# A four-stage transformer kernel: three blocks become one, with named waits between the stages

## The chip, the cores and the metric

The kernel runs on the 8 cores of one Trainium2 chip. Each core runs the same program on its own inputs; the cores exchange nothing. The metric is the device time of the slowest core, in microseconds, of one execution.

Engine names in the profile: PE is TensorE (matmuls), PEld its weight loads, DVE is VectorE, ACT is ScalarE, POOL is GpSimd, SP is the engine whose queue issues all DMAs here.

## The reference: four residual layers

`x` has shape (2, 1024, 256). Four layers are applied, each on a layer norm of `x` and added to it:

```python
x = x + linear_attention(_layernorm(x), ...)   # Q, K relu, V, U silu; KV = K^T V per head of 16; O = Q KV
x = x + ffn(_layernorm(x), ...)                # 256 -> 704: silu(gate) * up -> 256
x = x + latent_attention(_layernorm(x), ...)   # 16 heads, latent ranks 192 and 64, causal softmax
x = x + ffn(_layernorm(x), ...)                # the same weights as before
```

The linear attention needs the keys and values of all 1024 tokens of a batch, the latent attention the latents of all tokens. The output of the last two layers is kept for the tokens that a core owns.

## The kernel before, in words

Four cores share a batch. Each core holds all 1024 tokens of its batch as 8 tiles of 128 tokens (`x_res`, `L.tile(t)`), computes the first two layers for all of them, and the last two for its own 2 tiles (`OWN`, tiles 0 and 4). Products are made in two parts, high and low (`_hi`, `_lo`), for precision, so most matmuls come in threes.

The order of the work on each engine is written out by hand; engines meet through semaphores (`then_inc`, `wait_ge`). Each engine executes its instructions in the order written. The program has three blocks (`nc.Block()`), one after the other:

1. `linear_attention` (lines 180 to 663). At its end TensorE runs `project_out(t)` (line 630), VectorE adds the result to `x_res` (line 420), and the layer norm of tiles 0 to 3 for the next stage is made: statistics on VectorE, `inverse_deviation` on GpSimd (lines 165, 167), and then tiles 0 and 1 are normalised by ScalarE (line 539, `xn_done`) and tiles 2 and 3 by VectorE (line 174, `norm.out`). The adds of tiles 4 to 7 are left to the next stage (`add(-1)`, line 902).
2. `ffn` (lines 815 to 1017), in two chunks of 4 tiles. `turn_in(0)` transposes the normalised tiles (8 transposes of 128x128, line 959) into two PSUM banks, `turned[kk]`, one for each half kk of the 256 columns: first the four tiles of kk = 0, then the four of kk = 1. ScalarE copies a bank out as `xt_hi` (line 935), VectorE makes `xt_lo` (line 879), and `gate_up` (line 979) starts when `xt_hi` of kk = 0 is there. The block also starts, on SP's queue, the load of the late latent weights (`load_late_latent_weights`, line 691: `w_dq` and `w_proj`) into `wide`, in the place where the raw feed-forward weights lay while `linear_attention` split them (GpSimd, line 322). At its end: `down(c, FT)` (line 994), and `keep_queries(0)` on VectorE (line 793).
3. `latent_attention_and_ffn` (lines 1146 to 1813). It opens with `turn_xn(0)` on TensorE (line 1625), `multiply_outputs(0)` (line 784), `project(0)` (line 1636), and on VectorE with the adds of tiles 4 to 7 (line 1422), and tile 4's layer norm. From line 1755 on it loops over 16 heads; SP's queue issues 30 DMA transposes of the probabilities (line 1266).

At the end of a block every engine branches, and all five meet at a barrier: each reports to GpSimd, and is released by it into the next block. No engine starts the next stage before the last has ended this one. The names `barrier_..._gather` and `barrier_..._release` stand for it in the rows of the order below. The memory of one stage is given to the next.

Of the kernel before, what the change touches and what calls it, by code (L numbers as in the profile page):

```python
# [5 lines left out]


# [14 lines left out]
P = 128  # L22
# [3 lines left out]
KD = D // P  # L26
# [35 lines left out]
class Layers:  # L62
    pass


def emit(nc, ins, out):
    with ExitStack() as ctx:
# [55 lines left out]

        linear_attention(L)
        L.c_hi = L.sb("c_hi", [P, H // 2, D], F32R)
        L.c_lo = L.sb("c_lo", [P, H // 2, D], F32R)
        L.absorbed = Absorption(L)
        ffn(L)
        latent_attention_and_ffn(L)


# [48 lines left out]
def linear_attention(L):  # L180
    nc, ins = L.nc, L.ins
    with ExitStack() as ctx:
# [65 lines left out]

        block = ctx.enter_context(nc.Block())

        @block.sync
        def _(sp):
            x_rows = ins["x"].rearrange("(t p) d -> p t d", p=P)
# [34 lines left out]

        @block.gpsimd
        def _(pool):  # L290
            nc.gpsimd.memset(L.minus_half[:, :], -0.5).then_inc(consts, 1)
# [55 lines left out]

        @block.vector
        def _(dve):
            def x_statistics(i):  # L350
# [101 lines left out]

        @block.scalar
        def _(act):

# [85 lines left out]

        @block.tensor
        def _(pe):
            def product(dst, terms):
# [115 lines left out]
            for t in range(TPB):  # L660
                if t + 1 < TPB:
                    turn_o(t + 1)
                project_out(t)


# [149 lines left out]
def ffn(L):  # L815
# [4 lines left out]
    with ExitStack() as ctx:  # L820
# [37 lines left out]

        block = ctx.enter_context(nc.Block())

        @block.sync
        def _(sp):
            load_late_latent_weights(L, sp)

        @block.gpsimd
        def _(pool):
# [5 lines left out]
        @block.vector  # L872
        def _(dve):
            dve.wait_ge(L.w_ffn_loaded, 16 * 2)
# [23 lines left out]
            def add(c):  # L898
                for i, t in enumerate(chunks[c]):
                    if c >= 0 and i % 2 == 0:  # L900
                        dve.wait_ge(y_done, (tpc * c + i) // 2 + 1)
                    nc.vector.tensor_tensor(L.tile(t), L.tile(t), y_of(i), ALU.add).then_inc(x_added, 1)
# [24 lines left out]

        @block.scalar
        def _(act):
# [24 lines left out]
        @block.tensor  # L954
        def _(pe):
# [59 lines left out]

            turn_in(0)
            run_chunks(slot, drain)


# [126 lines left out]
def latent_attention_and_ffn(L):  # L1146
    nc = L.nc
    with ExitStack() as ctx:
# [103 lines left out]

        block = ctx.enter_context(nc.Block())

        @block.sync
        def _(sp):
            for h in range(LAST):
# [10 lines left out]

        @block.gpsimd
        def _(pool):  # L1270
            nc.gpsimd.memset(v16[:, :, RKV:RKV + 1], 1.0).then_inc(ones_set, 1)
# [62 lines left out]

        @block.vector
        def _(dve):
            def latents(i):
# [146 lines left out]

        @block.scalar
        def _(act):
            def copy_xt(i):
# [127 lines left out]

        @block.tensor
        def _(pe):
            def turn_xn(i):
# [194 lines left out]
            own_ffn.tensor(pe)  # L1813


def build_program(nc, shapes):
# [55 lines left out]
```

## Time and profile before

| | us |
|---|---|
| three timed runs | 222.88, 223.83, 243.06 |
| median | 223.83 |
| the profiled execution's own time | 222.71 |
| its span, slowest core (core 7) | 221.0 |
| spans of all cores | 217.2 to 221.0 |
| TensorE busy in the span | 205.2 (93%) |
| first crossing, from block 1 to 2 (core 7) | 53.37 to 53.95 |
| second crossing, from block 2 to 3 (core 7) | 105.75 to 106.08 |

The span runs from the first to the last instruction of a core; the execution's own time has 1.7 us around it. A time in a timeline is counted from the span's start. A merged row, such as `x8`, gives the first start, and the length from there to the last end. The end of a row is its start plus its length. The "idle before" in square brackets names what ended the idle time: `PEq L182` and `PEq L820` are the branches with which blocks 1 and 2 end.

### The profile page before, as it was taken

The page shows a single profiled execution, that of the slowest core. Times are in us where ns is not written, and L with a number is a line of the kernel's source. Part 1 is how long each engine was busy: PE and PEld are TensorE (multiplying, and loading weights), DVE is VectorE, ACT ScalarE, POOL GpSimd, SP SyncE. Part 2 cuts the span into 40 slices and gives each one's busy share as a digit, 9 for nine tenths or more (in the row PEclk, how much of TensorE's full clock was granted, in tenths as well). Part 3 has the DMA queues.
Part 4 walks back from the last instruction along what each step waited for, and adds up shares of the span by engine and source line. Part 5 has one row for each costly group of instructions (what it writes and reads, how often), then busy time and mean ns, then how long its engine had stood idle before and what let it go on. Part 6 is the DMA issues. An engine that isn't in the chain of part 4 may idle for free. (4 is left out here: it accounts for less than half of the span.)

```text
span 221.0 us, 4688 instructions; the slowest of 8 cores (217.2 to 221.0 us)
## 1 busy us (share of the span) xinstructions
PE 205.2 (93%) x1723; PEld 176.8 (80%) x1723; DVE 152.6 (69%) x395; ACT 126.7 (57%) x238; POOL 96.7 (44%) x155
## 2 busy tenths in 40 slices
PE   6759999888999999999999998999999998989994
PEld 6548998777788988789686786898788986989893
DVE  2747421896677555757779987999899989854353
ACT  2541756544634342235357579899789997722350
POOL 4317599253001000630175759888786982002000
PEclk9988999999999999999999999999999999999999
DMA  5989677000879200000000009999999999400001
GB/s 146 248 244 202 115 179 165 1 4 1 212 181 262 106 0 3 0 1 0 4 0 0 3 0 167 253 176 149 241 120 259 185 258 208 97 3 1 0 3 47
DMA packets 69144, 23.47 MB, mean 106 GB/s; under 512 B 58752, under 2 KB 69120, under 8 KB 69120
## 3 DMA queue, kind: packets, MB, share of 16 engines
q1 hardware_dynamic: 69120, 23.16, 52.8%
q8 instruction: 14, 0.23, 0.5%
q14 instruction: 10, 0.08, 0.2%
HBM read 11.36 MB, written 0.26 MB: 53 GB/s over the span
## 5 line engine op out<-in xcount | busy, mean ns | idle before, releaser
L1685 PE MATMUL pair<-b_kq 128*128 128x512 f32 x120 | 32.5, 406 | 1.6 <-DVE wide L1407 1.3
L165 POOL TENSOR_TENSOR ln_var_eps<-ln_mv,eps 128x1 f32<-128x1 f32 (+3 forms) x13 | 2.6, 199 | 64.5 <-DVE ln_mv L158 64.4
L1685 PEld LDWEIGHTS pair<-b_kq 128*128 128x128 f32 x120 | 21.1, 189 | 6.1 <-issue 1.8
L1719 PE MATMUL one<-b_v,b_p_hi 128*128 128x65 f16 (+1 forms) x384 | 19.8, 193 | 1.1 <-DVE wide L1415 0.7
L1719 PEld LDWEIGHTS one<-b_v,b_p_hi 128*128 128x128 f16 x384 | 18.1, 97 | 2.4 <-issue 1.1
L1313 POOL TENSOR_TENSOR wide<-wide 128x512 f16<-128x512 f32 x14 | 16.2, 1160 | 7.6 <-ACT wide L1567 6.1
L1719 PE MATMUL one<-b_v,b_p_lo 128*128 128x65 f16 x192 | 19.1, 193 | 0.0
L1407 DVE TENSOR_TENSOR wide<-pair,wide 128x1024 f16<-128x1024 f32 x15 | 18.3, 1221 | 0.8 <-DMA b_p_lo<-wide 0.6
L979 PE MATMUL pair<-f_xt_hi,gu_hi 128*128 128x512 f32 x44 | 17.6, 400 | 0.3 <-ACT f_xt_hi L935 0.3
L942 ACT ACTIVATE f_gate<-pair,gate_s 128x512 f32<-128x512 f32 (+1 forms) x12 | 8.3, 690 | 16.8 <-PE pair L979 16.7
L1719 PEld LDWEIGHTS one<-b_v,b_p_lo 128*128 128x128 f16 x192 | 17.7, 98 | 0.0
L1549 ACT ACTIVATE pair<-pair,b_neg_max 128x1024 f32<-128x1024 f32 x15 | 16.3, 1086 | 2.4 <-DVE b_neg_max L1389 2.3
L979 PE MATMUL pair<-f_xt_hi,gu_lo 128*128 128x512 f32 x44 | 17.4, 396 | 0.0
L1567 ACT ACTIVATE wide<-pair 128x1024 f16<-128x1024 f32 x15 | 15.4, 1025 | 1.9 <-DMA b_p_hi<-wide 1.9
L885 DVE SCALAR_TENSOR_TENSOR f_hid<-pair,up_s,f_gate 128x512 f32<-128x512 f32 (+1 forms) x12 | 9.0, 749 | 9.4 <-ACT f_gate L942 9.4
L945 ACT ACTIVATE f_h_hi<-f_hid 128x512 fp32r<-128x512 f32 (+1 forms) x12 | 7.6, 633 | 12.9 <-DVE f_hid L885 12.9
L1389 DVE CUSTOM_DVE_ANT_0 pair<-pair,mask,b_half_min 128x512 f32<-128x512 f32 x16 | 12.1, 759 | 2.6 <-PE pair L1685 0.4
L994 PE MATMUL one<-dn_hi,f_h_hi 128*128 128x256 f32 x48 | 13.5, 286 | 0.1
L979 PE MATMUL pair<-f_xt_lo,gu_hi 128*128 128x512 f32 x44 | 13.5, 395 | 0.0
L994 PE MATMUL one<-dn_lo,f_h_hi 128*128 128x256 f32 x48 | 13.2, 280 | 0.0
L174 DVE TENSOR_SCALAR ln_xn<-x_res,ln_mv,ln_rstd 128x256 f32<-128x256 f32 x24 | 11.4, 514 | 2.3 <-POOL ln_rstd L167 2.3
L1380 DVE TENSOR_REDUCE b_half_min<-pair 128x1 f32<-128x512 f32 x16 | 11.0, 690 | 2.6 <-PE pair L1685 1.4
(227 smaller groups left out, 604.6 us busy)
## 6 DMA issues: line engine op xcount, KB each, us to landing
wide<-in_w_proj SPq DMA_DIRECT2D x1, 2048.0 KB, 11.3
wide<-in_w_dq_nope_t SPq DMA_DIRECT2D x1, 1152.0 KB, 7.9
x_res<-in_x SPq DMA_DIRECT2D x3, 256.0 KB, 6.2
wide<-in_w_dq_nope_t SPq DMA_DIRECT2D x2, 384.0 KB, 10.3
wide<-in_gate_t SPq DMA_DIRECT2D x2, 320.0 KB, 6.6
wide<-in_up_t SPq DMA_DIRECT2D x2, 320.0 KB, 4.0
wide<-in_down_t SPq DMA_DIRECT2D x1, 640.0 KB, 5.5
w_dk<-in_w_dk_nope_t SPq DMA_DIRECT2D x1, 512.0 KB, 10.2
```

The source lines that it names most:

```text
L174: L.nc.vector.tensor_scalar(L.xn[:, s, :], L.tile(t), L.mv[:, s, 0:1], L.rstd[:, s:s + 1], ALU.subtract, ALU.mult).then_inc(norm.out, 1)
L885: nc.vector.scalar_tensor_tensor(out=hid[rows, t % 2, :], in0=up[rows, :], scalar=L.up_s[rows, t:t + 1], in1=gate[rows, t % 2, :], op0=ALU ...
L979: mm = nc.tensor.matmul(dst, wt[:, kk, w], xt[:, kk, chunk(c)], start=(part == 0 and kk == 0 and n == 0), stop=(part == 1 and kk == KD - 1))
L994: mm = nc.tensor.matmul(y_of(i), h[:, t, i * P:(i + 1) * P], w[:, t, :], start=(t == 0 and n == 0 and i % 2 == 0), stop=(t == FT and n == ...
L1313: nc.gpsimd.tensor_tensor(rows_lo[:, h % 2, columns(0)], probs[:, h % 2, columns(0)], rows_hi[:, h % 2, columns(0)], ALU.subtract).then_in ...
L1380: nc.vector.tensor_reduce(half_min[:, h % 2:h % 2 + 1], s_b[1][h % 2][:, 0, :], AX_X, ALU.min).then_inc(half_min_done, 1)
L1389: nc.vector.tensor_tensor_reduce(out=s, in0=s, in1=L.mask[:, :, :].rearrange("p r n -> p (r n)"), scale=1.0, scalar=half_min[:, h % 2:h % ...
L1407: nc.vector.tensor_tensor(rows_lo[:, h % 2, columns(1)], s_b[1][h % 2].rearrange("p a n -> p (a n)"), rows_hi[:, h % 2, columns(1)], ALU.s ...
L1549: nc.scalar.activation(dst, src, ACT.Exp, scale=-1.0, bias=neg_max[:, h % 2, i:i + 1]).then_inc(exp_done[i], 1)
L1567: nc.scalar.activation(rows_hi[:, h % 2, columns(i)], src, ACT.Copy).then_inc(rows_hi_done[i], 1)
L1685: mm = nc.tensor.matmul(s_b[i][h % 2][:, a, :], q[:, h % 2, own], keys[:, a * CH:(a + 1) * CH], start=(n == 0), stop=(n == len(terms) - 1))
L1719: mm = nc.tensor.matmul(o_b[:, i, 0:v.stop - v.start], pr[:, h % PT, first_block[i] + k, :], v16[:, k, v], start=(k == 0 and n == 0), stop ...
```

## The change

The stage functions no longer open a block. Each returns its five engine programs as a `Stage`, and `emit` opens one block, in which every engine runs its three programs one behind the other. The two inner barriers are gone. In their place stand waits on named semaphores, at the instructions that need something of the stage before:

- SP: the late latent weights wait for `gu_lo_done` at 3 (GpSimd has split the raw weights that lie in their place).
- VectorE: the adds of tiles 4 to 7 in the first feed-forward wait for `out_done`; in the third stage for `y_done` of their tile.
- TensorE: `turn_first` takes the place of `turn_in(0)`. It waits for `ot_lo_done` once, and for each tile's own normalisation, and transposes both halves of a tile before it goes to the next tile. `turn_xn(0)` of the third stage waits for the first feed-forward's `norm.out` and for `m_kept` at 2.
- GpSimd: the memset of ones waits for `y_done` at 4.

The diff, without the places where only `@block.x / def _(e)` became `def x(e)`:

```diff
+Stage = namedtuple("Stage", "sync gpsimd vector scalar tensor")
...
-        linear_attention(L)
+        attention = linear_attention(L)
...
-        ffn(L)
-        latent_attention_and_ffn(L)
+        first_ffn = ffn(L)
+        latent = latent_attention_and_ffn(L)
+
+        block = ctx.enter_context(nc.Block())
+
+        @block.sync
+        def _(sp):
+            attention.sync(sp)
+            first_ffn.sync(sp)
+            latent.sync(sp)
...
+        @block.tensor
+        def _(pe):
+            attention.tensor(pe)
+            first_ffn.tensor(pe)
+            latent.tensor(pe)
...
+        L.attention_weights_used = lambda sp: sp.wait_ge(gu_lo_done, KD + 1)
+        L.attention_out = lambda dve, t: dve.wait_ge(out_done, t + 1)
+        L.attention_turned_free = lambda pe: pe.wait_ge(ot_lo_done, TPB)
+        L.attention_normalised = lambda pe, t: (pe.wait_ge(xn_done, t + 1) if t in pairs[0] else
+                                                pe.wait_ge(norm.out, TPB + t - pairs[1][0] + 1))
+
+        return Stage(sync, gpsimd, vector, scalar, tensor)
...
+            L.attention_weights_used(sp)
             load_late_latent_weights(L, sp)
...
                 for i, t in enumerate(chunks[c]):
-                    if c >= 0 and i % 2 == 0:
+                    if c < 0:
+                        L.attention_out(dve, HALF + i)
+                    elif i % 2 == 0:
                         dve.wait_ge(y_done, (tpc * c + i) // 2 + 1)
                     nc.vector.tensor_tensor(L.tile(t), L.tile(t), y_of(i), ALU.add).then_inc(x_added, 1)
...
+            def turn_first():
+                L.attention_turned_free(pe)
+                for t in range(tpc):
+                    L.attention_normalised(pe, t)
+                    for kk in range(KD):
+                        mm = nc.tensor.transpose(turned[kk][:, t * P:(t + 1) * P], L.xn[:, t, kk * P:(kk + 1) * P],
+                                                 L.ident[:, :])
+                        if t == tpc - 1:
+                            mm.then_inc(xt_done, 1)
...
-            turn_in(0)
+            turn_first()
             run_chunks(slot, drain)
+
+        L.ffn_normalised = lambda pe: pe.wait_ge(norm.out, tpc * ncs)
+        L.ffn_out_done = lambda eng, t: eng.wait_ge(y_done, t // 2 + 1)
...
+            L.ffn_out_done(pool, TPB - 1)
             nc.gpsimd.memset(v16[:, :, RKV:RKV + 1], 1.0).then_inc(ones_set, 1)
...
                 for t in tiles:
+                    L.ffn_out_done(dve, t)
                     nc.vector.tensor_tensor(L.tile(t), L.tile(t), L.ffn_out(t - HALF), ALU.add).then_inc(ffn_added, 1)
...
                 if i >= 1:
                     pe.wait_ge(xt_copied, i)
+                else:
+                    L.ffn_normalised(pe)
+                    pe.wait_ge(absorbed.m_kept, 2)
```

TensorE at the end of the linear attention and the start of the feed-forward, before (`a_` and `f1_` name semaphores of the first and the second stage):

```order
L630 MATMUL one<-w_hi,a_ot_lo 128x256 [waits a_ot_lo_done]
L630 MATMUL one<-w_hi,a_ot_lo 128x256
L182 UNCONDITIONAL_BRANCH
L954 UNCONDITIONAL_BRANCH [waits barrier_Pool_Activation_PE_DVE_SP_release]
L959 MATMUL pair<-ident,ln_xn 128x128 x8
L979 MATMUL pair<-f_xt_hi,gu_hi 128x512 [waits f1_xt_hi_done]
```

and now:

```order
L659 MATMUL one<-w_hi,a_ot_lo 128x256
L1001 MATMUL pair<-ident,ln_xn 128x128 [waits a_xn_done,a_ot_lo_done]
L1001 MATMUL pair<-ident,ln_xn 128x128
L1001 MATMUL pair<-ident,ln_xn 128x128 [waits a_xn_done]
L1001 MATMUL pair<-ident,ln_xn 128x128
L1001 MATMUL pair<-ident,ln_xn 128x128 [waits a_ln_out]
L1001 MATMUL pair<-ident,ln_xn 128x128
L1001 MATMUL pair<-ident,ln_xn 128x128 [waits a_ln_out]
L1001 MATMUL pair<-ident,ln_xn 128x128
L1022 MATMUL pair<-f_xt_hi,gu_hi 128x512 [waits f1_xt_hi_done]
```

Two branches and the barrier are gone; the eight transposes stand directly behind the last output product, each pair behind its own tile's wait, and the kk = 0 half is complete with the seventh instead of the fourth.

TensorE at the end of the feed-forward and the start of the latent attention, before:

```order
L994 MATMUL one<-dn_lo,f_h_hi 128x256
L820 UNCONDITIONAL_BRANCH
L1616 UNCONDITIONAL_BRANCH [waits barrier_Pool_Activation_PE_DVE_SP_release]
L1625 MATMUL pair<-ident,ln_xn 128x128 x2
L784 MATMUL pair<-wide,w_dv 64x256 x4
L1636 MATMUL pair<-w_cqkr,b_xn_t 128x320 [waits b_xt_copied]
```

and now:

```order
L1037 MATMUL one<-dn_lo,f_h_hi 128x256
L1671 MATMUL pair<-ident,ln_xn 128x128 [waits m_kept,f1_ln_out]
L1671 MATMUL pair<-ident,ln_xn 128x128
L821 MATMUL pair<-wide,w_dv 64x256 x4
L1682 MATMUL pair<-w_cqkr,b_xn_t 128x320 [waits b_xt_copied]
```

The first transpose waits for two named semaphores instead of for all engines; what follows it is unchanged.

SP's queue around the late weights, before:

```order
L688 DMA sin<-in_sin 64x16
L182 UNCONDITIONAL_BRANCH
L861 UNCONDITIONAL_BRANCH [waits barrier_Pool_Activation_PE_DVE_SP_release]
L698 DMA wide<-in_w_dq_nope_t 128x12x192
```

and now:

```order
L725 DMA sin<-in_sin 64x16
L735 DMA wide<-in_w_dq_nope_t 128x12x192 [waits a_gu_lo_done]
L736 DMA wide<-in_w_dq_nope_t 128x12x64
L735 DMA wide<-in_w_dq_nope_t 128x4x192
L736 DMA wide<-in_w_dq_nope_t 128x4x64
L737 DMA wide<-in_w_proj 128x16x256
```

The five late loads keep their order, and wait for GpSimd's split of the raw weights alone.

## Rows read from the trace of the kernel before

**Rows 1.** The page: its first line and the engines' shares of the chain (4).

```profile
span 221.0 us, 4688 instructions; the slowest of 8 cores (217.2 to 221.0 us)
...
PE 35%; DMA 5%; DVE 5%; ACT 2%; issue 1%; POOL 0%; POOLq 0%; DVEq 0%; SPq 0%; ACTq 0%
```

**Rows 2.** The list of cores: span and mean granted TensorE clock of one.

```profile
core 7: 221.0 us, clock 0.990
```

**Rows 3.** Windows: stretch; PE, PEld, DVE, ACT, POOL busy; granted clock; DMA share; GB/s.

```profile
15.00:20.00 5.00, 4.59 (x19) 4.06 (x20) 3.29 (x12) 1.84 (x8) 2.04 (x6) 0.66 0.89 230
53.40:55.30 1.90, 1.07 (x8) 0.85 (x8) 0.22 (x1) 0.63 (x2) 0.00 (x0) 1.00 0.05 3
```

**Rows 4.** Timeline of TensorE, first crossing: start, length, line, tiles, idle before.

```profile
52.97 0.40 PE L630 MATMUL one<-w_hi,a_ot_lo 128*128 128x256 f32 x2
53.95 1.07 PE L959 MATMUL pair<-ident,ln_xn 128*128 128x128 f32 x8 [0.58 <-PEq L182]
55.32 0.50 PE L979 MATMUL pair<-f_xt_hi,gu_hi 128*128 128x512 f32 x1 [0.31 <-ACT f_xt_hi L935]
```

**Rows 5.** The instructions of line 959: ns min/median/max, first and last start.

```profile
L959 PE MATMUL pair<-ident,ln_xn x16: 272/272/301, 53.9 to 70.3; 128*128 128x128 f32 x16
```

**Rows 6.** Timeline of ScalarE and VectorE, first crossing.

```profile
51.94 1.08 ACT L539 ACTIVATE ln_xn<-x_res,shift,ln_rstd 128x256 f32<-128x256 f32 x2
54.67 1.09 ACT L935 ACTIVATE f_xt_hi<-pair 128x512 fp32r<-128x512 f32 x2 [1.65 <-PE pair L959]
...
52.89 0.73 DVE L174 TENSOR_SCALAR ln_xn<-x_res,ln_mv,ln_rstd 128x256 f32<-128x256 f32 x2 [0.39 <-POOL ln_rstd L167]
```

**Rows 7.** Timeline of TensorE, second crossing.

```profile
105.47 0.28 PE L994 MATMUL one<-dn_lo,f_h_hi 128*128 128x256 f32 x1
106.08 0.41 PE L1625 MATMUL pair<-ident,ln_xn 128*128 128x128 f32 x2 [0.33 <-PEq L820]
...
108.61 0.42 PE L1625 MATMUL pair<-ident,ln_xn 128*128 128x128 f32 x2
```

**Rows 8.** Timeline of ScalarE and VectorE, second crossing.

```profile
105.07 0.20 ACT L952 ACTIVATE spare<-eps 128x1 f32<-128x1 f32 x1
...
104.51 0.88 DVE L793 TENSOR_SCALAR m_absorbed<-pair,qw 128x256 f32<-128x256 f32 x2
106.08 0.42 DVE L1422 TENSOR_TENSOR x_res<-x_res,one 128x256 f32<-128x256 f32 x1 [0.69 <-PEq L820]
...
108.12 0.41 DVE L174 TENSOR_SCALAR ln_xn<-x_res,ln_mv,ln_rstd 128x256 f32<-128x256 f32 x1
```

**Rows 9.** Timeline of GpSimd: the last use of the feed-forward's raw weights.

```profile
34.74 3.56 POOL L322 TENSOR_TENSOR dn_lo<-wide,dn_hi 128x1536 fp32r<-128x1536 f32 x1
```

**Rows 10.** Timeline of SP's queue: the last early load and the first late one.

```profile
36.46 0.58 SPq L688 DMA_DIRECT2D sin<-in_sin  x1
...
53.91 0.38 SPq L698 DMA_DIRECT2D wide<-in_w_dq_nope_t  x1
```

**Rows 11.** The page's 40 slices of 5.5 us: tenths of DMA share.

```profile
DMA  5989677000879200000000009999999999400001
```

**Rows 12.** The instructions of line 942: ns min/median/max, first and last start.

```profile
L942 ACT ACTIVATE f_gate<-pair,gate_s x12: 683/691/693, 58.5 to 100.7; 128x512 f32<-128x512 f32 x10, 64x512 f32<-64x512 f32 x2
```

**Rows 13.** The chain of core 7, third stage: start, length, what.

```profile
148.89 6.67 DMA b_p_lo<-wide
...
205.42 5.97 PE pair L1108 x48
```

**Rows 14.** The chain of core 6, third stage.

```profile
105.69 0.41 PE pair L1625 x2
...
205.66 5.97 PE pair L1108 x48
```

**Rows 15.** The chain of core 0, third stage.

```profile
104.54 0.41 PE pair L1625 x2
...
202.60 5.96 PE pair L1108 x48
```

More of the change, by code:

```diff
@@ L8 @@
+from collections import namedtuple
 from contextlib import ExitStack
@@ L127, in emit, with _ @@
         L.absorbed = Absorption(L)
-        ffn(L)
-        latent_attention_and_ffn(L)
+        first_ffn = ffn(L)
[6 more added lines that the diff above has]
+            latent.sync(sp)
+        @block.gpsimd
+        def _(pool):
+            attention.gpsimd(pool)
+            first_ffn.gpsimd(pool)
+            latent.gpsimd(pool)
+        @block.vector
+        def _(dve):
+            attention.vector(dve)
+            first_ffn.vector(dve)
+            latent.vector(dve)
+        @block.scalar
+        def _(act):
+            attention.scalar(act)
+            first_ffn.scalar(act)
+            latent.scalar(act)
+        @block.tensor
[3 more added lines that the diff above has]
+            latent.tensor(pe)
 class Norm:
@@ L247, in linear_attention, with sync @@
         of_half = lambda f: slice(f * HALF * HA, (f + 1) * HALF * HA)
-        block = ctx.enter_context(nc.Block())
-        @block.sync
-        def _(sp):
+        def sync(sp):
             x_rows = ins["x"].rearrange("(t p) d -> p t d", p=P)
@@ L287, in _, with gpsimd @@
             load_early_latent_weights(L, sp)
-        @block.gpsimd
-        def _(pool):
+        def gpsimd(pool):
             nc.gpsimd.memset(L.minus_half[:, :], -0.5).then_inc(consts, 1)
@@ L346, in _, with vector @@
             inverse_deviation(L, pool, norm, pairs[1], TPB + 4, len(groups) + 2)
-        @block.vector
-        def _(dve):
+        def vector(dve):
             def x_statistics(i):
@@ L451, in _, with scalar @@
             normalise(L, dve, norm, pairs[1], pairs[1][0], len(groups) + 2)
-        @block.scalar
-        def _(act):
+        def scalar(act):
             act.wait_ge(consts, 2)
@@ L540, in _, with tensor @@
                                      scale=L.rstd[:, t:t + 1]).then_inc(xn_done, 1)
-        @block.tensor
-        def _(pe):
+        def tensor(pe):
             def product(dst, terms):
@@ L857, in run_chunks, with sync, gpsimd @@
             drain(ncs - 1)
-        block = ctx.enter_context(nc.Block())
-        @block.sync
-        def _(sp):
+        def sync(sp):
+            L.attention_weights_used(sp)
             load_late_latent_weights(L, sp)
-        @block.gpsimd
-        def _(pool):
+        def gpsimd(pool):
             for c in range(ncs):
@@ L870, in _, with vector @@
             scale_rope_queries(L, pool)
-        @block.vector
-        def _(dve):
+        def vector(dve):
             dve.wait_ge(L.w_ffn_loaded, 16 * 2)
@@ L926, in _, with scalar @@
             run_chunks(slot, lambda c: L.absorbed.keep_queries(dve, 0))
-        @block.scalar
-        def _(act):
+        def scalar(act):
             act.wait_ge(L.w_ffn_loaded, 16 * 2)
@@ L952, in _, with tensor @@
             nc.scalar.activation(L.spare[:, 22:23], L.eps[:, 0:1], ACT.Exp)
-        @block.tensor
-        def _(pe):
+        def tensor(pe):
             def turn_in(c):
@@ L1014, in drain @@
                 down(c, FT)
-            turn_in(0)
+            turn_first()
             run_chunks(slot, drain)
+        L.ffn_normalised = lambda pe: pe.wait_ge(norm.out, tpc * ncs)
+        L.ffn_out_done = lambda eng, t: eng.wait_ge(y_done, t // 2 + 1)
+        return Stage(sync, gpsimd, vector, scalar, tensor)
 class OwnFfn:
@@ L1251, in latent_attention_and_ffn, with sync @@
         turned_late = late_b[:, 0:NOWN * P].rearrange("p (t n) -> p t n", n=P)
-        block = ctx.enter_context(nc.Block())
-        @block.sync
-        def _(sp):
+        def sync(sp):
             for h in range(LAST):
@@ L1267, in _, with gpsimd @@
             own_ffn.sync(sp)
-        @block.gpsimd
-        def _(pool):
+        def gpsimd(pool):
+            L.ffn_out_done(pool, TPB - 1)
             nc.gpsimd.memset(v16[:, :, RKV:RKV + 1], 1.0).then_inc(ones_set, 1)
@@ L1333, in _, with vector @@
                 inverse_deviation(L, pool, norm, [n], HALF + n + 1, 3 + n)
-        @block.vector
-        def _(dve):
+        def vector(dve):
             def latents(i):
@@ L1483, in _, with scalar @@
             own_ffn.vector(dve)
-        @block.scalar
-        def _(act):
+        def scalar(act):
             def copy_xt(i):
@@ L1614, in _, with tensor @@
             own_ffn.scalar(act)
-        @block.tensor
-        def _(pe):
+        def tensor(pe):
             def turn_xn(i):
@@ L1813, in _ @@
             own_ffn.tensor(pe)
+        return Stage(sync, gpsimd, vector, scalar, tensor)
 def build_program(nc, shapes):
```

## The prediction

> **What bounds the kernel now.** I read the page first, then the list of cores, the chain of waits, and the timelines of all engines around the two places where the blocks meet. The time is that of the slowest core, core 7, whose span is 221.0 us in an execution of 222.71 us [rows 1, 2]; so 1.7 us lie outside the span. TensorE bounds: it has 35% of the chain that ended last, and no other engine or the DMAs have more than 5% [rows 1]. (The rest of the span is before the point where the chain begins, at the second crossing.) So a gap counts where TensorE stands in it, and the reader should look for TensorE's rows there.
>
> At the **first crossing** TensorE's last output product starts 0.12 after 52.97 and ends at 53.37. (Two products of 256 columns take 0.40, one takes 0.28, so each starts 0.12 after the one before [rows 4, 7].) VectorE normalises tiles 2 and 3 until 52.89 + 0.73 = 53.62, ScalarE its two until 53.02 [rows 6]. TensorE goes on at 53.95, 0.33 after VectorE's end, and the row names the branch of the block's end as releaser [rows 4]. Then come eight transposes, ScalarE's copy at 54.67 [rows 6], and the gate products at 55.32 [rows 4]. At the **second crossing** TensorE itself ends last, at 105.47 + 0.28 = 105.75, and goes on at 106.08, again 0.33 later [rows 7]. ScalarE was done at 105.27 and VectorE at 105.39 [rows 8]. Between the crossings TensorE waits for nothing longer than those gate products do. The granted clock is 1.00 in the first crossing, the upper level of 2.4 GHz, though TensorE stands there almost half of the time; it is below 1.00 early in the span, where ScalarE waits for weights [rows 3]. So no clock is lost at the crossings that a shorter gap could give back.
>
> **The change, part by part.**
>
> *First crossing.* Without the barrier TensorE can start its transposes one step behind its last product: 52.97 + 0.12 + 0.12 = 53.21. Tiles 0 and 1 are normalised by then (53.02); tile 2 follows near 53.26 and tile 3 at 53.62 [rows 6]. A step between transposes is (1.07 - 0.27) / 7 = 0.114 us, with 0.27 for the last alone [rows 4, 5]. So the seventh, the first that needs tile 3, comes at 53.21 + 6 x 0.114 = 53.89, after tile 3 is there, and all tile waits are met without standing. But now ScalarE's first copy needs the seventh transpose, not the fourth, since the tiles' halves alternate. Before, the fourth ended at 53.95 + 3 x 0.114 + 0.27 = 54.56, and the copy came 0.11 later. Now the seventh ends at 53.89 + 0.27 = 54.16, the copy comes at 54.27, **0.40 us earlier**; the gate products, behind that copy, move by the same. So of the 0.74 us by which TensorE starts earlier, the new order of the halves gives back 0.34. Bounds for this term: at most 0.74, if ScalarE's second copy should count instead; at least 0, if the four separate waits each cost about as much as one hand-over from TensorE to ScalarE (0.11). I take 0.40, from the rows of these very instructions.
>
> *Second crossing.* TensorE's first transpose waits for `m_kept`, VectorE's last work, done at 105.39 [rows 8], and for the normalised tiles, done long before. It follows the last product by one step: 105.59 in place of 106.08 [rows 7], **0.49 us earlier**. What would be late next is tile 4's normalisation, which TensorE takes at 108.61 [rows 7] and VectorE has ready at 108.12 + 0.41 = 108.53 [rows 8]. VectorE's chain to it begins at 106.08 with the add of tile 4, and now can begin at about 105.42: its `y_done` comes with the fourth of the last eight products, 105.75 - 4 x 0.12 = 105.27, before VectorE is free. So tile 4 is ready near 107.87, and TensorE asks at 108.12: 0.25 us of cover. The memset on GpSimd waits for `y_done` at 105.75, and nobody needs GpSimd until VectorE's statistics, a microsecond later. Bounds: at most 0.49; at least 0, if VectorE's chain did not move at all, since tile 4 is ready only 0.08 before TensorE takes it.
>
> *The waits on VectorE* for `out_done` and `y_done`: the adds of tiles 4 to 7 in the feed-forward stand behind both `xt_lo` copies, some 3 us after the last output product; nothing stands. Cost 0.
>
> *The late weights* on SP's queue started at 53.91, behind the barrier. The queue issued its last early load by 36.46 + 0.58 = 37.04 [rows 10], and GpSimd releases the place at 34.74 + 3.56 = 38.30 [rows 9]. So they start at 38.3, 15.6 us earlier, in slices 8 to 10, where the DMAs stand still [rows 11]. Their first use is behind the feed-forward, so earlier arrival gains nothing. The cost is what the transfers do to engines at work. ScalarE's twelve gate activations lie under moving DMAs (slices 11 to 14) and still ones (slices 15 to 18), and take between 683 and 693 ns [rows 11, 12]. Cost 0; at most 10 / 690 of the 15 us of the attention's tail, 0.2 us. SP's next work, the DMA transposes, lies 80 us later.
>
> The **sum** is 0.40 + 0.49 = 0.89 us, with bounds from 0 (less the 0.2 of the early transfers) to 0.74 + 0.49 = 1.23. The profiled execution would take 222.71 - 0.89 = 221.8. The undisturbed runs shown are 222.71, 222.88 and 223.83; the third timed run, 243.06, is a disturbed one and I leave it out. Their mean is 223.14, and less 0.89 it is **222.3 us**. Against the reported median of 223.83 that is 0.7% less, of which 0.3% is only that median's place among the runs.
>
> *A rule against the rows.* Both gaps last 0.33 us from the last engine's end to TensorE's start, at two places and with different engines last [rows 4, 7, 8]; the whole 0.33 goes with the barrier in my sum. The Trainium skill prices the branch alone: about 51 ns for a branch that is always taken (Advanced Engine Details and Errata, Control Flow Timing). If only the branches were saved, two at each crossing, the sum would be an estimated 0.2 us and the time about 222.9.
> The Trainium skill also says that a taken branch breaks the sequential fetch of instructions, and that a target outside the two loaded pages must first be fetched by DMA (Runtime: NRT & Kernel Launch, Instruction fetch mechanics). No stall of that kind can be larger than the 0.33 that the rows show, and the two equal gaps speak against one.
>
> **The rivals.**
>
> 1. *The barrier goes and the time stays*: the new waits put TensorE back. For it: the reordered halves already eat 0.34, and in the second crossing only 0.25 us of cover stands behind. Against it: every producer's end is in the rows, before TensorE needs it. The gain would be 0 to 0.3, the time about 223.0.
> 2. *The head loop sheds its slips.* The third stage, from its first transpose to the last layer's first gate product, takes 205.42 - 106.08 = 99.34 us on core 7 [rows 7, 13], but 202.60 - 104.54 = 98.06 on core 0 [rows 15]. Core 7's chain passes through a DMA transpose of 6.67 us that TensorE waits for [rows 13]; core 0's passes through none in the loop. If earlier starts or different phases spare the late cores this, 99.34 - 98.06 = 1.3 us more go: 221.0. Nothing in the change touches the loop, so this would be chance.
> 3. *The other side, slower*: the same place in reverse. Core 6 takes 205.66 - 105.69 = 99.97 us, 1.91 more than core 0 [rows 14, 15]. If the core that enters last meets such delays twice, its stage lasts 98.06 + 2 x 1.91 = 101.88. From 106.08 - 0.89 = 105.19 that gives 207.07, against 205.66 of the latest core now: 1.4 us more, and about 224.5. It decides from an excess of 205.66 - 105.19 - 98.06 = 2.4 us on; no core shows more than 1.91.
> 4. *The early transfers slow the attention's tail*, which is bound by VectorE and GpSimd rather than by TensorE alone. With the bound of 0.2 the gain is 0.7: inside the forecast's range. Rows of one operation under both conditions speak against it.
>
> **How the numbers follow.** The forecast, a gain of 0.4 to 1.2 us, has 0.70. Rival 1 has 0.12, rival 2 0.08, rival 3 0.10; rival 4 lies in the first. The likeliest is the forecast: 222.3 us. The range goes from 222.3 - 1.3 - 0.4 = 220.6 (rival 2 with the upper bound of the sum) to 224.4 (no gain on top of the highest undisturbed run, 223.83, with part of rival 3). A measurement of this kernel can tell 2% from no change, and 2% is 4.5 us; no case here reaches that. So within 2% has 0.94; 0.03 each are left for faster and slower, for something that the rows do not show.
>
> **What would show it.** In the changed kernel's timeline the first transpose of the feed-forward should follow the last output product by about 0.12 us, with no idle time behind a branch. ScalarE's first copy should come 0.9 us after the last output product's end (before: 54.67 - 53.37 = 1.30). The third stage's first transpose should follow its predecessor by 0.12, and tile 4's transpose should not be released by VectorE. The stretch from the last output product's end to the third stage's first transpose, 106.08 - 53.37 = 52.71 before, should be 51.82. The late weights should be issued at 38.3, with the gate activations and the attention's tail as long as before. The prediction is wrong if TensorE idles between the seventh transpose and its predecessors for a tile, if a row of the attention's tail grows, or if the third stage's length changes by over a microsecond on the late cores.

## The result, and the profile of the changed kernel

| us | before | changed |
|---|---|---|
| median of 18 runs | 223.8 | 222.22 |
| lowest and highest | 221.59 to 243.06 | 221.15 to 223.47 |
| profiled execution | 222.71 | 222.72 |
| its span | 221.0 (core 7) | 221.0 (core 1) |

The ratio of the changed kernel's runs to those of the kernel before is 0.9954, with a 95% interval from 0.9932 to 0.9977. Taken of 223, that is 1.0 us less, between 0.5 and 1.5. The medians in the table lie 1.58 us apart, just outside that, so the gain in time is known to about half a microsecond. The forecast was 0.89 us less and a time of 222.3. Runs in which one die was disturbed, as that of 243.06, are left out of the comparison.

The two profiled executions happen to be equally long, so they are compared part by part. The page and the list of cores of the changed kernel:

```profile
span 221.0 us, 4668 instructions; the slowest of 8 cores (217.5 to 221.0 us)
...
PE 66%; DVE 11%; DMA 11%; ACT 5%; issue 3%; SPq 2%; POOL 0%; POOLq 0%; DVEq 0%; ACTq 0%
...
DMA  6987399298800000000000009999999999500001
```

```profile
core 1: 221.0 us, clock 0.992
core 7: 218.9 us, clock 1.000
```

The last line of the page answers [rows 11]: the transfers of the late weights have left slices 11 to 14 and stand in slices 8 to 11. The chain now reaches back through the whole span, so its shares are not those of [rows 1], which covered the third stage alone.

The first crossing on core 1 (timelines of TensorE, ScalarE and VectorE; to be laid beside [rows 4, 6]):

```profile
53.07 0.40 PE L659 MATMUL one<-w_hi,a_ot_lo 128*128 128x256 f32 x2
53.31 1.03 PE L1001 MATMUL pair<-ident,ln_xn 128*128 128x128 f32 x8
54.98 0.50 PE L1022 MATMUL pair<-f_xt_hi,gu_hi 128*128 128x512 f32 x1 [0.64 <-ACT f_xt_hi L969]
...
54.33 1.09 ACT L969 ACTIVATE f_xt_hi<-pair 128x512 fp32r<-128x512 f32 x2 [1.21 <-PE pair L1001]
...
52.99 0.74 DVE L210 TENSOR_SCALAR ln_xn<-x_res,ln_mv,ln_rstd 128x256 f32<-128x256 f32 x2 [0.39 <-POOL ln_rstd L203]
```

TensorE's first transpose starts 0.24 us behind the start of the last row of output products, in place of 0.98. No idle time stands before it, and no branch. TensorE waits for ScalarE's copy before the gate products, as before, but for 0.64 us in place of 0.31. From the last output row's start to the gate products it takes 54.98 - 53.07 = 1.91 us, before 55.32 - 52.97 = 2.35.

The second crossing (timelines of TensorE and VectorE; beside [rows 7, 8]):

```profile
105.12 0.28 PE L1037 MATMUL one<-dn_lo,f_h_hi 128*128 128x256 f32 x1
105.25 0.38 PE L1671 MATMUL pair<-ident,ln_xn 128*128 128x128 f32 x2
106.57 1.34 PE L1682 MATMUL pair<-w_cqkr,b_xn_t 128*128 128x320 f32 x4
107.75 0.38 PE L1671 MATMUL pair<-ident,ln_xn 128*128 128x128 f32 x2
...
104.97 0.42 DVE L1467 TENSOR_TENSOR x_res<-x_res,one 128x256 f32<-128x256 f32 x1
107.01 0.41 DVE L210 TENSOR_SCALAR ln_xn<-x_res,ln_mv,ln_rstd 128x256 f32<-128x256 f32 x1
```

The first transpose comes 0.13 us behind the start of the last down product, before 0.61. Tile 4's normalisation ends at 107.42, and its transposes follow line 1682 directly at 107.75, with no wait. Both distances, 1.91 and 0.12 now and 2.35 and 0.61 before, hold on all eight cores within 0.02 us. Together the crossings took 2.96 us and now take 2.04: 0.92 us less.

The profiled execution lost them again elsewhere. Core 1's third stage, from its first transpose to the last layer's gates (line 1156), takes 205.87 - 105.25 = 100.62 us; core 7's took 99.34 before [rows 7, 13]. Chain of waits of core 1, and below it what waited for DMA transposes between 125 and 190 us (us in total, times, longest):

```profile
148.48 6.75 DMA b_p_lo<-wide
...
176.28 7.05 DMA b_p_lo<-wide
...
205.87 5.90 PE pair L1156 x48
```

```profile
POOL wide L1358 <- DMA b_p_lo<-wide: 3.8, 2, 2.1
ACT wide L1611 <- DMA b_p_hi<-wide: 2.4, 3, 1.2
PE one L1765 <- DMA b_p_lo<-wide: 2.3, 2, 1.3
DVE wide L1451 <- DMA b_p_lo<-wide: 2.2, 2, 1.2
```

Balance against core 7 before: the last output row starts 0.10 later, the crossings take 0.92 less, the feed-forward's body 0.01 less, the third stage 1.28 more, and the end after the last layer's gates 15.13 in place of 15.58, 0.45 less. That sums to 0.

### The profile page after: what moved, and what is told of

The parts are those of the page before. It is cut to its first block, busy times and chain, and to the rows that moved or that the text cites. A ratio compares the mean times of both kernels' runs of the same rounds, so it can differ in the third digit from the quotient of the medians.

```text
span 221.0 us, 4668 instructions; the slowest of 8 cores (217.5 to 221.0 us)
## 1 busy us (share of the span) xinstructions
PE 204.9 (93%) x1723; PEld 177.1 (80%) x1723; DVE 150.4 (68%) x395; ACT 126.6 (57%) x238; POOL 96.7 (44%) x155
## 4 chain that ended last, share of the span: by engine, by line
PE 66%; DVE 11%; DMA 11%; ACT 5%; issue 3%; SPq 2%; POOL 0%; POOLq 0%; DVEq 0%; ACTq 0%
PE pair L1022 13%; PE pair L1731 8%; DMA b_p_lo<-wide 6%; PE one L1037 6%; PE pair L607 6%; PE one L1765 6%; DMA w_raw<-in_wo_t 4%; PE pair L1156 4%; PE pair L1832 3%; PE pair L576 3%; PE pair L1716 2%; PE pair L1682 2%; PE one L1165 2%; PE one L807 2%; DVE wide L1451 2%
## 5 line engine op out<-in xcount | busy, mean ns | idle before, releaser
L925 DVE TENSOR_TENSOR f_h_lo<-f_hid,f_h_hi 128x512 fp32r<-128x512 f32 x10 | 8.2, 819 | 6.3 <-ACT f_h_hi L979 6.3
```

## The experiments

Each kernel was timed in five rounds beside the kernel before, on one of three chips; the 1st set of the change is the result above. On the first chip ran second barrier back and the first sets of halves first, late weights late and short low transposes; on the second, first barrier back, second barrier doubled, the change's 2nd and halves first's 2nd set; on the third the rest. Two tables carry the results. The first has distances from the profiles, which repeat on all eight cores within 0.03 us of the value given: **A** from the start of the last output row to the first gate products, **B** from the start of the last down product to the third stage's first transpose. The second has the third stages' lengths. "Mean core" is the mean span over all cores and compared runs, less that of the kernel before on the same chip, with its 95% interval. It is surer than the time, which only the slowest core makes. Its interval holds the scatter between the executions of one set; kernels whose crossings are alike turn out to differ by more than it.

| kernel | A | B | A + B less 2.96 | mean core, less before | ratio of times, interval |
|---|---|---|---|---|---|
| before | 2.35 | 0.61 | 0 | | |
| the change, 1st set | 1.91 | 0.12 | -0.93 | | 0.9954, 0.9932 to 0.9977 |
| the change, 2nd | 1.91 | 0.12 | -0.93 | -1.34 ± 0.30 | 0.9939, 0.9916 to 0.9963 |
| the change, 3rd | 1.91 | 0.12 | -0.93 | -1.24 ± 0.32 | 0.9931, 0.9902 to 0.9960 |
| second barrier back | 1.91 | 0.75 | -0.30 | -0.29 ± 0.22 | 0.9988, 0.9962 to 1.0015 |
| second barrier doubled | 1.91 | 1.34 | +0.29 | +0.29 ± 0.28 | 1.0023, 0.9996 to 1.0051 |
| first barrier back | 2.83 | 0.12 | -0.01 | -0.05 ± 0.24 | 1.0009, 0.9981 to 1.0037 |
| halves first, 1st | 1.79 | 0.12 | -1.05 | -1.37 ± 0.19 | 0.9950, 0.9930 to 0.9971 |
| halves first, 2nd | 1.79 | 0.12 | -1.05 | -1.43 ± 0.29 | 0.9923, 0.9893 to 0.9952 |
| halves first, 3rd | 1.79 | 0.12 | -1.05 | -1.33 ± 0.30 | 0.9942, 0.9912 to 0.9972 |
| late weights late, 1st | 1.91 | 0.12 | -0.93 | -0.94 ± 0.20 | 0.9963, 0.9947 to 0.9979 |
| late weights late, 2nd | 1.91 | 0.12 | -0.93 | -1.72 ± 0.31 | 0.9906, 0.9873 to 0.9939 |
| short low transposes, 1st | 1.91 | 0.12 | -0.93 | -1.27 ± 0.16 | 0.9956, 0.9942 to 0.9971 |
| short low transposes, 2nd | 1.91 | 0.12 | -0.93 | -1.72 ± 0.34 | 0.9881, 0.9844 to 0.9919 |

| profile | third stages of the eight cores, us | their mean |
|---|---|---|
| before | 98.06 to 99.97 | 98.75 |
| the change, three profiles | 97.98 to 100.62; 98.47 to 100.39; 97.97 to 100.38 | 99.08; 99.14; 98.72 |
| second barrier doubled | 98.05 to 101.01 | 99.16 |
| second barrier back | 98.03 to 99.14 | 98.48 |
| first barrier back | 98.06 to 100.64 | 99.09 |
| halves first, three profiles | 98.01 to 99.56; 97.86 to 99.03; 97.99 to 99.91 | 98.37; 98.22; 98.92 |
| late weights late, two profiles | 97.98 to 98.55; 98.07 to 99.44 | 98.14; 98.61 |
| short low transposes, two profiles | 97.98 to 98.26; 98.02 to 98.41 | 98.09; 98.19 |

### One barrier at a time

The second barrier put back:

```diff
-        block = ctx.enter_context(nc.Block())
+        with nc.Block() as block:    # attention and first_ffn
...
+        with nc.Block() as block:    # latent
```

> The change, with the barrier between the feed-forward and the latent attention put back and the first crossing left without one. Theory (each crossing gives what stood in TensorE's way): the first transpose of the third stage comes 0.61 us after the start of the last down product again (0.12 to 0.13 with the change, 0.61 before), the gates of the feed-forward stay 1.91 us behind the last output row, and the time is 0.48 above the change's: a ratio to before near 0.998. Rival (the barriers were free, and the difference between the kernels is chance of the head loop): ratio as the change's 0.9954, and no move of these two distances that shows in the time.

Timelines of TensorE and VectorE on core 5:

```profile
105.35 0.28 PE L1051 MATMUL one<-dn_lo,f_h_hi 128*128 128x256 f32 x1
106.10 0.41 PE L1685 MATMUL pair<-ident,ln_xn 128*128 128x128 f32 x2 [0.47 <-PEq L135]
...
105.95 0.42 DVE L1481 TENSOR_TENSOR x_res<-x_res,one 128x256 f32<-128x256 f32 x1 [0.67 <-PEq L135]
```

B is 0.75, not the 0.61 expected. The mean core confirms the sum: 0.29 less than before, where the distances say 0.30. The 0.14 above the old barrier's 0.61 stands on TensorE alone: VectorE starts at 105.95, the transpose 0.15 later, where in the kernel before both started at 106.08 [rows 7, 8]. What TensorE has to pass there and had not before are the two named waits, and they are the likeliest cause: behind a barrier they stand in the open, while in the change TensorE passes them as its last products still run. No run takes the waits away by themselves, and VectorE, which has one new wait at the same place, starts no later than before; so this cause is argued and not shown.

The first barrier put back, in the same way:

> The change, with the barrier between the linear attention and the feed-forward put back, the second crossing left without one, and the turning still tile by tile. Theory: the barrier releases TensorE 0.33 us after VectorE's last normalisation, and one more step for the named waits that now stand exposed (the second barrier, put back, cost 0.75 us in place of 0.61). The seventh transpose governs the copy, so the gates stand 2.35 + 0.34 + up to 0.2 = 2.7 to 2.9 us behind the last output row's start (2.35 before, 1.91 with the change). The second crossing stays at 0.12. The sum against the kernel before is -0.49 + 0.35 to 0.55: a ratio near 1.000. Rival (the new order of the turning is harmless or gives the gain, the barrier costs nothing): gates at 2.35 or less, ratio as the change's.

Timeline of TensorE on core 1:

```profile
53.28 0.40 PE L673 MATMUL one<-w_hi,a_ot_lo 128*128 128x256 f32 x2
54.41 1.06 PE L1015 MATMUL pair<-ident,ln_xn 128*128 128x128 f32 x8 [0.73 <-PEq L135]
56.12 0.50 PE L1036 MATMUL pair<-f_xt_hi,gu_hi 128*128 128x512 f32 x1 [0.64 <-ACT f_xt_hi L983]
```

A is 2.83, in the middle of what was expected: 2.35 of the kernel before, 0.34 for the alternating halves, 0.14 as at the second barrier. The transposes start 0.15 us later than before behind the last output row (54.41 - 53.28 = 1.13 against 0.98), and the way from the first transpose to the gate products grows from 1.37 to 1.71 us, by 0.34. So turning tile by tile behind a barrier loses 0.34 us, as the prediction's step had it, and this kernel, with the whole second crossing gained, is no faster than before (-0.05 ± 0.24). ScalarE's copy is what TensorE waits for, 0.64 us.

The second barrier with an empty block behind it:

> The kernel with the second barrier put back, and an empty block behind it, so that all engines meet twice in a row there; the first crossing is as in the change. It prices one barrier by itself, with every engine already at rest. Theory: a barrier costs about what stood between the last engine's end and TensorE's start, 0.33 us, so the first transpose comes 1.0 to 1.1 us behind the last down product in place of 0.75, and the rest is as in that run. Rival (the 0.33 was mostly the tail of the last engine's own instruction): under 0.2 us more. Rival by the rule on instruction fetch (a taken branch can force a fetch): over 1 us more.

The first transpose on core 5 (timeline of TensorE):

```profile
105.76 0.41 PE L1706 MATMUL pair<-ident,ln_xn 128*128 128x128 f32 x2 [1.06 <-PEq L161]
```

B is 1.34, so a barrier at which all engines already rest, with the branches of its block, costs 0.59 us. That is neither the 0.33 of the theory, nor under 0.2, nor over 1: all three were off. A likely reason is that 0.33 counts only from the end of the last instruction, and part of a barrier's way runs while that instruction is still at work; no run shows this by itself. The Trainium skill prices a branch at about 51 ns (Advanced Engine Details and Errata, Control Flow Timing); that is less than a tenth of the 0.59.

### The order of the first turning

```diff
-                for t in range(tpc):
-                    L.attention_normalised(pe, t)
-                    for kk in range(KD):
+                for kk in range(KD):
+                    for t in range(tpc):
+                        if kk == 0:
+                            L.attention_normalised(pe, t)
                         mm = nc.tensor.transpose(...)
-                        if t == tpc - 1:
-                            mm.then_inc(xt_done, 1)
+                    mm.then_inc(xt_done, 1)
```

> The change, but the first turning goes half by half again (all four tiles of kk = 0, then those of kk = 1), each tile of the first half behind its own wait. Theory: tile 3 is normalised 0.65 us after the start of the last output row, the fourth transpose follows it at once, and ScalarE's copy needs that one and not the seventh. The copy comes 0.24 us earlier than in the change, and so do the gate products: 1.67 us behind the last output row's start in place of 1.91. The time is 0.2 below the change's, which five rounds can't tell apart; the rows can. Rival (the order by tiles is what gives the first crossing its gain): the gates come as late as in the change or later.

Timelines on core 4 (TensorE, its weight loads, ScalarE, VectorE):

```profile
53.16 0.40 PE L659 MATMUL one<-w_hi,a_ot_lo 128*128 128x256 f32 x2
53.41 1.25 PE L1002 MATMUL pair<-ident,ln_xn 128*128 128x128 f32 x8
54.96 0.50 PE L1022 MATMUL pair<-f_xt_hi,gu_hi 128*128 128x512 f32 x1 [0.31 <-ACT f_xt_hi L969]
...
53.88 0.53 PEld L1002 LDWEIGHTS pair<-ident,ln_xn 128*128 128x128 f32 x5 [0.19 <-DVE ln_xn L210]
...
54.31 1.09 ACT L969 ACTIVATE f_xt_hi<-pair 128x512 fp32r<-128x512 f32 x2 [1.09 <-PE pair L1002]
...
53.09 0.74 DVE L210 TENSOR_SCALAR ln_xn<-x_res,ln_mv,ln_rstd 128x256 f32<-128x256 f32 x2 [0.39 <-POOL ln_rstd L203]
```

Tile 3 is normalised at 53.83. The fourth transpose's load starts at 53.88, and ScalarE's copy follows at 54.31, 1.15 us behind the start of the last output row at 53.16; in the change it was 1.26. So the copy no longer waits for the seventh transpose, but only 0.12 us are won, half of what was expected. The expectation had left out that the load of the fourth transpose starts 0.05 after its releaser, and that the longest of these transposes takes 0.33 us, where those of a stream take 0.27. Now it is tile 3's normalisation that bounds the crossing. Once more on the second chip, beside the change:

> The change itself once more, on the same chip as the other kernels of this call. Expected: gates 1.91 us behind the last output row, first transpose of the third stage 0.12 us behind the last down product, as in its first profile; ratio 0.9954 within 0.002; third stages between 98.0 and 100.6 us long, in another distribution over the cores than in the first profile if late DMA transposes set them by chance.

> The variant with the halves turned one after the other once more, beside the change on the same chip. Its gates stood 1.79 us behind the last output row in place of 1.91. Theory: 0.12 us are saved again, a ratio some 0.0005 below the change's of the same call, not separable by time. Rival: the times part by more than that, since the third stage takes up or gives back more than the crossing moves.

The distances came out as expected in both. The change gains more than they say (-1.34 ± 0.30 against -0.93), and halves first too; between the two kernels there is 0.09 us of mean core, where 0.12 was expected, well inside the intervals.

### The late weights at their old time

```diff
-        L.attention_weights_used = lambda sp: sp.wait_ge(gu_lo_done, KD + 1)
+        L.attention_weights_used = lambda sp: (sp.wait_ge(gu_lo_done, KD + 1), sp.wait_ge(out_done, TPB))
```

> The change, but SP also waits for the last output product before it issues the late weights, as the barrier made it do. Theory: the transfers cost the attention's tail nothing when early, so the time and the length of the tail (from TensorE's last query product at about 41 us to its last output product) stay those of the change within 0.1 us; the issue moves from about 40 to 53.5 us. Rival (early transfers slow the tail by up to 0.2 us, or disturb something later): the tail is 0.1 to 0.2 us shorter here, and the time below the change's.

Timeline of SP's queue on core 3:

```profile
54.42 0.39 SPq L735 DMA_DIRECT2D wide<-in_w_dq_nope_t  x1
```

The tail of the attention, from the start of TensorE's last query product to the start of its last output row, takes 12.23 to 12.27 us on every core of every profile of this study: before, with early weights, and with late ones. So the early transfers cost the tail nothing, though they fill the DMA engines there. In the change the windows of core 1 (columns: length, busy time and instructions of each engine, TensorE's granted clock, busy share of the DMA engines, GB/s) come first, and those of core 3 with late weights behind them:

```profile
40.00:45.00 5.00, 4.26 (x29) 3.25 (x28) 4.40 (x14) 3.23 (x10) 2.47 (x5) 1.00 0.39 71
45.00:50.00 5.00, 4.21 (x36) 4.00 (x35) 4.78 (x15) 1.90 (x6) 2.62 (x5) 1.00 0.98 261
50.00:53.40 3.40, 3.35 (x27) 3.03 (x26) 2.93 (x15) 1.86 (x5) 2.19 (x6) 1.00 0.89 177
...
45.00:50.00 5.00, 4.16 (x32) 3.71 (x32) 4.78 (x15) 2.46 (x8) 3.04 (x6) 1.00 0.02 5
50.00:54.00 4.00, 3.94 (x32) 3.63 (x31) 3.53 (x16) 2.16 (x6) 2.63 (x7) 1.00 0.02 2
```

From 45 us on the DMA share stands at 0.98 and 0.89 with early weights and at 0.02 with late ones. The mean core fell by 0.94 us, as the distances say; the change itself did not run on this chip, so the two are set side by side on the third.

### All at once on one more chip

> The change, on one chip with the three kernels of this call. By the rows of the crossings (2.96 us for both together before, 2.03 with the change) every core should be 0.93 us shorter than with the kernel before; on the last chip the mean over all cores and runs fell by 1.34 us. Theory (the crossings are all of it): the mean core span falls by 0.9 to 1.1 here. Rival (something else gives 0.3 to 0.4 more, the early late weights for one): it falls by 1.3 again, and by 0.95 in the kernel with its late weights late.

> The change with its late weights issued behind the last output product, now beside the change on the same chip. Theory: the mean core span is that of the change within 0.15 us. Rival: it is 0.3 to 0.4 us longer, and then the early weights take part in the gain.

> The first turning half by half with a wait for each tile. Theory: the mean core span is 0.12 us shorter than the change's of this call. Rival: no difference, or one of over 0.3 us that the crossing (1.79 us in place of 1.91) does not explain.

The change fell by 1.24 ± 0.32, between theory and rival. Late weights late fell by 1.72 ± 0.31, which is 0.48 ± 0.28 us below the change, in a kernel that differs in nothing but when SP issues five loads; on the first chip the same kernel stood at -0.94 while halves first stood at -1.37, the other way round. So the early weights are not what gives the change more than 0.93, and that rival falls. Differences of 0.3 to 0.8 us between kernels whose crossings are alike remain unexplained, and a difference of that size in the mean core is no evidence for any single cause. Halves first stood 0.09 below the change again, 0.12 expected.

### The DMA transposes in the head loop

This kernel leaves out all but the first block of each of the low parts' DMA transposes from the fourth head on, so its output is not the reference's.

```diff
+                    if turned is p_lo and h >= PT:
+                        n = 1
                     sp.dma_start_transpose(turned[:, h % PT, 0:n, :], rows[:, h % 2, 0:n * P]).then_inc(...)
```

> The change, with the DMA transposes of the low parts from head 3 on cut from 12 blocks to 1, so that the output is not the reference's; all waits, matmuls and issues stay. It asks where the cores' third stages get their different lengths (97.98 to 100.62 us from the first transpose to the last layer's gates with the change, 98.06 to 99.97 before). Theory (rivals 2 and 3 of the prediction: late DMA transposes): all eight cores come to 98.0 within 0.3, none has a DMA transpose in its chain of waits, and the slowest core's time falls by 1 to 2 us, ratio 0.988 to 0.992. Rival (the lengths come from elsewhere, the instruction streams or the clock): lengths still spread over 1.5 us or more, ratio as the change's 0.9954.

> The change with the low parts' DMA transposes from head 3 on cut to 1 block of 12 (the output is not the reference's), beside the change on the same chip. Its third stages were all 97.98 to 98.26 us long, but its time was no better than the change's. Theory: the mean core span falls below the change's by the mean excess of the change's third stages over 98.1 (0.2 to 1.0 us in its profiles), and the slowest core's time by little, since the slowest core is set by the weights' arrival in the first 40 us as much as by the loop. Rival (the loop's delays do set the slowest core): the time falls by 1 us or more below the change's.

All third stages come to 97.98 to 98.41 us in both profiles, close to the 98.0 within 0.3 of the theory. Of core 1's waits for the low parts' transposes, 3.8 us on GpSimd, 2.3 on TensorE and 2.2 on VectorE in the change, none is left. So most of the excess of the third stages, up to 2.6 us, is late DMA transposes. The expectation that no DMA transpose stands in a chain was missed: a high part's stands in the chain of two cores in the first profile and of three in the second, core 1 with its 98.41 among them.

The time did not fall to the ratio expected on the first chip (0.9956 in place of 0.988 to 0.992); there the third stages of the other kernels had little excess to lose (means 98.14 to 98.48). On the last chip the slowest core's mean span fell 1.2 ± 0.6 us below the change's (218.82 against 220.00), and the ratio is 0.9881. That is what the rival of the second expectation said, that the loop's delays do set the slowest core. It is not settled: late weights late, on the same chip and with all its transposes, has the same mean core (-1.72), and its slowest core is only 0.6 ± 0.7 above this kernel's. So the transposes set the length of the third stage, and how much of the time hangs on them remains open; how late they are varies from run to run.

## Why the prediction held, and which of its steps missed

- **What bounds.** TensorE stood at both crossings, and both gaps closed. Right. One reading beside it was not: the stretch of 15 to 20 us with the clock at 0.66 [rows 3] is not one in which ScalarE waits for weights; that wait of 3.25 us ends at 13.93, and behind it ScalarE waits 3.15 us for TensorE. Nothing at the crossings hangs on it.
- **First crossing, 0.40 us.** Measured 0.44 (A from 2.35 to 1.91). TensorE started one step behind its last product, and no tile was waited for, as worked out. Eight transposes in a stream took 1.03 and not 1.07, which is the difference. That the alternating halves give back 0.34 of the 0.74 was borne out by the first barrier back, whose way from the first transpose to the gate products is just that much longer.
- **Second crossing, 0.49 us.** Measured 0.48 to 0.49. Tile 4 was in time, with 0.33 us of cover, 0.25 predicted. The stretch from the last output product's end to the third stage's first transpose is 105.25 - 53.47 = 51.78 us on core 1, 51.82 predicted.
- **The waits on VectorE, 0.** The feed-forward's body takes 50.07 to 50.19 us in all profiles, before and after. Right.
- **The late weights, 0, issued at 38.3.** Cost right (the tail's 12.25 us). The issue came at 40.39 on core 1, since GpSimd was at the raw weights until 40.36 there; on core 0 it came at 38.98. The wait was named rightly, but its time, read from one core, was off by up to 2 us. This timeline shows the wait (SP, then GpSimd):

```profile
38.45 0.58 SPq L725 DMA_DIRECT2D sin<-in_sin  x1
40.39 0.39 SPq L735 DMA_DIRECT2D wide<-in_w_dq_nope_t  x1
...
36.86 3.50 POOL L354 TENSOR_TENSOR dn_lo<-wide,dn_hi 128x1536 fp32r<-128x1536 f32 x1
```

- **The sum, 0.89.** The distances give 0.93; the runs give 1.0 (0.5 to 1.5), and the mean core 1.34 ± 0.30 and 1.24 ± 0.32 in two more sets. Kernels that keep a barrier lie on the line that the distances draw, within 0.04 us: -0.29 for -0.30, -0.05 for -0.01, +0.29 for +0.29; with intervals of 0.2 to 0.3 us, agreement as close as this is partly luck. Kernels without one lie 0 to 0.8 below it. Where this rest comes from is open; the distances, the tail, the feed-forward's body and the end after the last gates (15.1 to 15.3 us on average in every profile) do not hold it. Nor does the granted clock: its mean over all cores and compared executions is 0.992 to 0.994 in every set, and lowest, 0.9923, in late weights late's second set, which gained as much as any. What is left are the first 40 us and the head loop, which both vary by more than 2 us between the cores of one execution (the start of the last output row from 50.65 to 53.10 before).
- **The time, 222.3.** Measured 222.22. A hit as close as this is partly luck: the base of 223.14 came from three runs and lies 0.7 under the median of the eighteen, 223.8, and the medians then fell by 1.58, 0.7 more than the forecast. The two offset each other.
- **The rule of branches.** By it 0.2 us would have gone, and the distances give 0.93. The rows' 0.33 for the barrier was nearer, and still short: a barrier at rest costs 0.59. The sum did not suffer, since its terms were taken from TensorE's starts and not from the 0.33.
- **Rival 1** (the time stays) fell: its 0.25 us of cover held.
- **Rivals 2 and 3** (late DMA transposes) name a mechanism that is real: with the transposes cut, the spread of the third stages is gone. But their bound was too narrow: I took 1.91 us as the most a core loses, from eight cores of one execution, and set 2.4 as the point from which the kernel would be slower. Core 1 of the first profile lost 2.64 (100.62 - 97.98), and that execution, at 222.72, was indeed no faster than the profiled one before. With it one of the signs of being wrong that the prediction had named did appear, a third stage changed by over a microsecond on the slowest core (100.62 against 99.34). The change is not shown to be its cause: the means over the cores are 99.08, 99.14 and 98.72 in three profiles, against 98.75 in the only one of the kernel before.
- **Rival 4** fell by the tail's constant 12.25 us.

## What to carry to other kernels

Between stages a barrier costs what TensorE stands. At the second crossing that was 0.49 us when it went, 0.63 when it was put back and 0.59 for one more; at the first, put back alone, 0.92. Named waits that are met before TensorE gets there cost nothing that shows. When a stall before a step goes, look at what the step's order makes the next engine wait for. Tile by tile, the copy needed the seventh transpose and not the fourth, and that took 0.34 of the 0.74 us by which TensorE started earlier. But undoing the order gave only 0.12 back, since tile 3's normalisation then came last: work out the next limit before counting on the whole. Price local changes by distances between rows that repeat on every core, and the time's range by what varies between cores and runs, with more than one execution for its bound.

## What the runs showed of the hardware

- A second barrier of all five engines, met at rest and with its block's branches, took 0.59 us (B 1.34 against 0.75); in the kernel before 0.33 us were seen behind the last engine's last instruction.
- With two named waits on TensorE behind the second barrier its first transpose came 0.14 us later (B 0.75 against 0.61); without the barrier the same two waits add nothing to the one step of 0.12. That the waits are the cause of the 0.14 is argued.
- Transfers at a 0.89 to 0.98 share of the DMA engines beside the attention's tail left its 12.25 us as they were, within 0.02, against a share of 0.02 in the kernel with late weights.
- With the low parts' DMA transposes cut, the third stages of all cores took 97.98 to 98.41 us. With all of them, single cores took up to 101.01 (second barrier doubled), and three low parts' transposes of 5.4 to 6.8 us stand in the chain of that core.
